# A conv, sort, attention and expert kernel on one core: the last image's two bodies merged into one, with own expert weights and four PSUM banks for its last half, and stores and small expert weights moved to ScalarE's queue

**Profiler page.** How to read it: one execution, slowest core, us unless ns; L and a number is a source line. 1 busy time by engine, 2 the same in 40 slices (tenths; PEclk the granted TensorE clock), 3 DMA queues, 4 the chain that set the end, 5 groups by cost and what they waited for, 6 DMA issues and landing times.

```text
span 4925.1 us, 59870 instructions
## 1 busy us (share of the span) xinstructions
PE 3975.1 (81%) x19410; PEld 2674.8 (54%) x19410; DVE 4278.7 (87%) x5380; ACT 2954.3 (60%) x7241; POOL 894.7 (18%) x580
## 2 busy tenths in 40 slices
PE   5747748989798988989798988989798987767587
PEld 3616424667456654567456654566456653545354
DVE  1098999999999999999999999999999999999521
ACT  4526526687467846687467846687467855555452
POOL 2317000242005300242005300242005210000000
PEclk8878869999899988999799988999799988978798
DMA  4314100232013210232013210232013210010001
GB/s 131 98 35 124 35 0 18 75 101 69 5 43 110 79 36 18 75 102 68 7 43 110 79 36 18 67 104 67 13 43 109 71 40 13 22 29 27 10 22 39
DMA packets 226079, 269.71 MB, mean 55 GB/s; under 512 B 26831, under 2 KB 188506, under 8 KB 225626
## 3 DMA queue, kind: packets, MB, share of 16 engines
q0 software_dynamic: 46080, 151.03, 10.6%
q1 hardware_dynamic: 179674, 114.65, 7.9%
HBM read 242.25 MB, written 23.34 MB: 54 GB/s over the span
## 4 chain that ended last, share of the span: by engine, by line
PE 38%; DVE 33%; issue 12%; ACT 9%; DMA 4%; POOL 3%; SPq 1%; DVEq 0%; another core or an unknown queue 0%; ACTq 0%; POOLq 0%
PE bank L597 6%; PE bank L1633 4%; PE bank L1628 4%; PE bank L1613 3%; PE bank L1298 3%; POOL gath L759 3%; DMA gath<-quads,idx 3%; DVE srt_b L873 2%; DVE srt_b L881 2%; DVE srt_a L796 2%; DVE srt_b L796 2%; PE bank L569 2%; PE bank L1225 2%; PE bank L1218 2%; DVE srt_a L893 2%
## 5 line engine op out<-in xcount | busy, mean ns | idle before, releaser
L759 POOL DMA_INDIRECT gath<-quads,idx x576 | 894.5, 1553 | 3083.4 <-DVE idx L722 2005.3
L597 PE MATMUL bank<-diag,gath 128*128 128x128 f32 x4608 | 612.4, 295 | 167.6 <-DMA gath<-quads,idx 166.8
L639 ACT ACTIVATE diag<-ident,w 128x128 f32<-128x128 f32 x2304 | 704.6, 393 | 20.3 <-DVE w L737 20.2
L597 PEld LDWEIGHTS bank<-diag,gath 128*128 128x128 f32 x4608 | 591.3, 210 | 203.1 <-DMA gath<-quads,idx 126.9
L1613 PEld LDWEIGHTS bank<-e2w,act 128*128 128x128 f32 (+1 forms) x3072 | 409.8, 198 | 161.7 <-issue 157.3
L1628 PE MATMUL bank<-mu_t,e2w 128*128 128x512 f32 (+1 forms) x768 | 424.0, 635 | 86.4 <-DMA e2w<-moe_w_t 39.9
L1633 PE MATMUL bank<-gated_u,e2w 128*128 128x512 f32 (+1 forms) x768 | 426.1, 638 | 34.2 <-DVE act L1713 31.9
L1713 DVE TENSOR_TENSOR act<-act,bank 128x512 f32<-128x512 f32 (+1 forms) x384 | 261.3, 680 | 180.0 <-PE bank L1633 159.5
L1613 PE MATMUL bank<-e2w,act 128*128 128x128 f32 (+1 forms) x3072 | 415.0, 282 | 1.6 <-DVE act L1713 1.6
L873 DVE TENSOR_TENSOR srt_b<-srt_a 128x1024 f32<-128x1024 f32 x192 | 351.3, 1830 | 1.2
L881 DVE TENSOR_TENSOR srt_b<-srt_a 128x1024 f32<-128x1024 f32 x192 | 351.0, 1828 | 0.0
(11 more groups left out here) (348 smaller groups left out, 8161.5 us busy)
## 6 DMA issues: line engine op xcount, KB each, us to landing
e2w<-moe_w_t SPq DMA_DIRECT2D x256, 170.5 KB
quads<-xn_tok SPq DMA_DIRECT2D x256, 64.0 KB
e1w<-L_ffn_w SPq DMA_DIRECT2D x256, 64.0 KB, 1.9
e2w<-moe_w_t SPq DMA_DIRECT2D x256, 64.0 KB
gath<-quads,idx POOLq DMA_INDIRECT x576
e2w<-moe_w_t SPq DMA_DIRECT2D x128, 42.5 KB
x_tok<-x SPq DMA_DIRECT2D x8, 512.0 KB, 4.1
out<-tm SPq DMA_DIRECT2D x16, 256.0 KB, 2.3
```

The source lines that it names most:

```text
L597: ins = T.matmul(FB[q % 2][:, k * P:(k + 1) * P], gath[:, g % 2, k, s * C:(s + 1) * C], diag[:, g % 2, 4 * k + s], start=(s == 0), stop=(s ...
L639: ins = SC.activation(diag[:, g % 2, n], ident[:], ACT.Copy, scale=w[:, n:n + 1])
L759: pool.indirect_dma_start(gath[:, g % 2, k], None, quads, bass.IndirectOffsetOnAxis(idx[:, TG * g + k:TG * g + k + 1], 0)).then_inc(sem["g ...
```

**Starting point.**

| | before |
|---|---|
| median of 3 runs, us | 4932.3 (4931.25 to 4941.95) |
| profiled execution, its own time / span, us | 4926.88 / 4925.1 |
| PE busy, us (share) | 3975.1 (81%) |
| VectorE busy, us (share) | 4278.7 (87%) |
| ScalarE busy, us (share) | 2954.3 (60%) |
| GpSimd busy, us (share) | 894.7 (18%) |

**Task.**

```
x = x + deformable_conv(group_norm(x))            # 9 taps, bilinear gather by learned offsets
x = x + top_ranks(corr(group_norm(x)))            # 1024x1024 correlation, each row sorted, 128 ranks kept
t = t + window_attention(ln(t))                   # windows of 4, 16 and 32 keys
t = t + moe_gelu(ln(t))                           # 8 experts of 128x128 and 128x128, top 2
t = t + ssm(ln(t))                                # conv of 4 taps, 8 heads, state 32
t = t + moe_silu(ln(t))                           # 8 experts of 128x341 (twice) and 341x128, top 2:
        h = silu(x @ w1.T) * (x @ w3.T);  y = h @ w2.T;  out = sum over e of gate_e * y_e
```

**Modification.**

- The drain body is gone. The late body now holds C of three half images (the last one too) and M of four, interleaved by new strings; the strings of the other bodies are new too.
- For the last half image M reads eight experts' weights from eight places of their own, in the sort's buffers `srt_a`, `srt_b` and `corr`, loaded once the last sort is over, and uses four PSUM banks (`FB` and two of `MB`) in place of two.
- An expert's weights are packed: one transfer in place of five for the second experts (`moe2_w_t`), one in place of two for the first (`moe1_w_t`).
- ScalarE's queue issues the 32 stores to `quads` (16 behind each half of the normalised image) and the first experts' weights.
- The zeroing of `quads` moves ahead of the constant loads, with a semaphore of its own.

```diff
+    DVE_late=(
...
+        "SCSSSSSSMSSCCMSSCCMSSSSSSSCMSSCMSSMSSCSSSCMCSSCMCSSCMSSSSMSSSSSMSSSSMSSSSSSSMSSCMSSCMSSSSSSSSCSS"
+        "SCMSSCMSSCMCSSCCMSSCMSSCMCSSSSCSSSMCSSCSSCMSSCMSSCCSSSSCSSCSSCSSMSSMSSSSMSSMSMSMSMSMCCMMCCMCCMCM"
+        "CMCCCCCCMMMMMMCCMMCCMCCCCCCCMCMCMCCCMCMCCMCCMMCMMMMMMMMMMMMMMMMMMMMMMMMMMMMMMMMM"
+    ),
...
-    DVE_drain=(
-        "MCMCMMMMMMCCCMCMCMCMMCCCCCCMMMCMCCCMCMCCCCMCMCCMCMCCMMCCMCCMCCMCMMMMMMMMMMMMMMMMMMMMMMMMMMMMMMMM"
-        "MMMM"
-    ),
...
-            e2_in0=80 * 4, e2_in1=80 * 4, gate_diag=E8, m_ps=7 * E8, m_sb=4 * E8, hh=3 * E8, y2_ps=3 * E8, out_sb=1,
+            e2_in0=16 * 4, e2_in1=16 * 4, gate_diag=E8, m_ps=7 * E8, m_sb=4 * E8, hh=3 * E8, y2_ps=3 * E8, out_sb=1,
...
-        n_loads = [0]
+        last_in = [ctx.enter_context(nc.semaphore(f"last_in{e}")) for e in range(E8)]
+        zeroed = ctx.enter_context(nc.semaphore("zeroed"))
+        n_loads, n_zeros = [0], [0]
...
                 sp.dma_start(dst[:], A[name]).then_inc(early, 16)
+            sp_zero_quads(sp)
...
-        def sp_F(sp, i):
+        def store_quads(act, i, h):
+
             q = quads.rearrange("(y x) (s c) -> y x s c", x=CELL, c=C)
-            for t in range(NT):
-                if t % 4 == 0:
-                    sp.wait_ge(sem["xn_tok"], img("xn_tok", i, t // 4 + 1))
-                    settle(sp)
-                if t == 0:
-                    sp.wait_ge(sem["gath0"], img("gath0", i, 0))
-                    settle(sp)
-                    sp.wait_ge(sem["gath1"], img("gath1", i, 0))
-                    settle(sp)
+            act.wait_ge(sem["xn_tok"], img("xn_tok", i, h + 1))
+            settle(act)
+            if isinstance(i, int) and i == 0 and h == 0:
+                act.wait_ge(zeroed, 16 * n_zeros[0])
+            if h == 0:
+                for k in range(2):
+                    act.wait_ge(sem["gath%d" % k], img("gath%d" % k, i, 0))
+                    settle(act)
+            for t in range(4 * h, 4 * h + 4):
                 for dy in range(2):
                     for dx in range(2):
                         there = q[ROWS * t + 1 - dy:ROWS * t + 1 - dy + ROWS, 1 - dx:1 - dx + WIDTH, 2 * dy + dx]
-                        sp.dma_start(there, xn_tok[:, t]).then_inc(sem["quad_out"], 16)
-                if t % 4 == 3:
-                    yield
+                        act.dma_start(there, xn_tok[:, t]).then_inc(sem["quad_out"], 16)
...
                 SC.activation(half4(xn_tok, h), FB[h][:], ACT.Identity).then_inc(sem["xn_tok"], 1)
                 yield
+                store_quads(act, i, h)
+                yield
             if isinstance(i, int) and i == 0:
                 yield from act_prep(act)
...
-        def sp_C(sp, i, h):
-            for e in range(E8):
-                if e >= E1_SLOTS:
-                    sp.wait_ge(sem["y1_ps"], unit("y1_ps", i, h, e - E1_SLOTS + 1))
-                else:
-                    sp.wait_ge(sem["y1_ps"], unit("y1_ps", i, h, 0))
-                settle(sp)
-                sp.dma_start(e1w[:, e % E1_SLOTS, 0], A["L2_ffn_w1"][e]).then_inc(sem["e1_in%d" % (e % E1_SLOTS)], 16)
-                sp.dma_start(e1w[:, e % E1_SLOTS, 1], A["L2_ffn_w2"][e]).then_inc(sem["e1_in%d" % (e % E1_SLOTS)], 16)
-                yield
+        def fetch_e1(act, e):
+
+            act.dma_start(e1w[:, e % E1_SLOTS].rearrange("p a c -> p (a c)"), A["moe1_w_t"][e]).then_inc(
+                sem["e1_in%d" % (e % E1_SLOTS)], 16)
...
 
         def act_C(act, i, h):
+            act.wait_ge(sem["y1_ps"], unit("y1_ps", i, h, 0))
+            settle(act)
+            for e in range(E1_SLOTS):
+                fetch_e1(act, e)
+            yield
...
+                if e + E1_SLOTS < E8:
+                    fetch_e1(act, e + E1_SLOTS)
...
+        def last_unit(i, h):
+            return isinstance(i, int) and i == IMGS - 1 and h == 1
+
+        def experts_w(i, h, e):
+
+            if not last_unit(i, h):
+                return e2w[:, e % 2]
+            size = 2 * HID + 3 * C
+            home = (srt_a, srt_b, corr)[e // 3][:].rearrange("p g n -> p (g n)")
+            return home[:, e % 3 * size:(e % 3 + 1) * size]
+
+        def wide_banks(i, h):
+
+            return (FB[0], FB[1], MB[0], MB[1]) if last_unit(i, h) else (MB[0], MB[1])
+
         def sp_M(sp, i, h):
             for e in range(E8):
-                sp.wait_ge(sem["y2_ps"], unit("y2_ps", i, h, max(0, 3 * (e - 1))))
+                if last_unit(i, h):
+                    sp.wait_ge(sem["ranked"], unit("ranked", i, h))
+                else:
+                    sp.wait_ge(sem["y2_ps"], unit("y2_ps", i, h, max(0, 3 * (e - 1))))
                 settle(sp)
-                sp.dma_start(e2w[:, e % 2, 0:HID], A["moe2_w1_t"][e]).then_inc(sem["e2_in%d" % (e % 2)], 16)
-                sp.dma_start(e2w[:, e % 2, W3:W3 + HID], A["moe2_w3_t"][e]).then_inc(sem["e2_in%d" % (e % 2)], 16)
-                for k, m in enumerate(HTILES):
-                    sp.dma_start(e2w[0:m, e % 2, W2 + k * C:W2 + (k + 1) * C],
-                                 A["moe2_w2_t"][e, k * P:k * P + m]).then_inc(sem["e2_in%d" % (e % 2)], 16)
+                arrived = last_in[e] if last_unit(i, h) else sem["e2_in%d" % (e % 2)]
+                sp.dma_start(experts_w(i, h, e), A["moe2_w_t"][e]).then_inc(arrived, 16)
...
+            X = wide_banks(i, h)
             pe.wait_ge(sem["m_utsb"], unit("m_utsb", i, h))
+            if last_unit(i, h):
+                pe.wait_ge(sem["corr_sb"], img("corr_sb", i))
...
-                e, k = divmod(n - 2, 7)
-                if n < 2:
+                if n < len(X):
                     return
+                e, k = divmod(n - len(X), 7)
...
-                        pe.wait_ge(sem["e2_in%d" % (e % 2)], unit("e2_in%d" % (e % 2), i, h, 80 * (e // 2 + 1)))
+                        if last_unit(i, h):
+                            pe.wait_ge(last_in[e], 16)
+                        else:
+                            pe.wait_ge(sem["e2_in%d" % (e % 2)], unit("e2_in%d" % (e % 2), i, h, 16 * (e // 2 + 1)))
                     bank_free(r)
-                    T.matmul(MB[r % 2][0:m, :], e2w[:, e % 2, k * P:k * P + m], mu_t[:], start=True, stop=True).then_inc(sem["m_ps"], 1)
+                    T.matmul(X[r % len(X)][0:m, :], experts_w(i, h, e)[:, k * P:k * P + m], mu_t[:], start=True, stop=True).then_inc(sem["m_ps"], 1)
                     yield
                     r += 1
...
-            body(IMGS, False, False, True)
-
-        def second_of(make, eng, i, sort, second):
-
-            if second and sort:
+
+        def second_of(make, eng, i, first, sort, second):
+
+            if second and not first:
+                return both(make(eng, i - 1, 1), make(eng, i, 0), make(eng, i, 1))
+            if second:
                 return both(make(eng, i - 1, 1), make(eng, i, 0))
-            if second:
-                return make(eng, i - 1, 1)
             if sort:
                 return make(eng, i, 0)
             return both()
 
-        def experts_of(make, eng, i, second):
-            return both(make(eng, i - 1, 0), make(eng, i - 1, 1)) if second else both()
+        def experts_of(make, eng, i, first, second):
+
+            if not second:
+                return both()
+            if first:
+                return both(make(eng, i - 1, 0), make(eng, i - 1, 1))
+            return both(make(eng, i - 1, 0), make(eng, i - 1, 1), make(eng, i, 0), make(eng, i, 1))
...
+    w2 = np.zeros((E8, len(HTILES) * P, C), np.float32)
+    w2[:, 0:HID] = a["L3_ffn_w2"].transpose(0, 2, 1)
+    w2 = w2.reshape(E8, len(HTILES), P, C).transpose(0, 2, 1, 3).reshape(E8, P, len(HTILES) * C)
+    packed = np.concatenate([a["L3_ffn_w1"].transpose(0, 2, 1), a["L3_ffn_w3"].transpose(0, 2, 1), w2], 2)
```

More of the change, by code:

```diff
@@ L45 @@
     SP_fill=(
-        "FFF"
+        "F"
     ),
@@ L55 @@
         "FFFFFFFFFFFFFFFFFFFFFFFFFFFFFFFFFFFFFFFFFFFFFFFFFFFFFFFFFFFFFFFFFFFFFFFFFFFFFFFFFFFFFFFFFFFFFFFF"
-        "FFFFFFFFFFFFFFFFFFFFFFFFFFFFFFFFFFF"
+        "FFFFFFFFFFFFFFFFFFFFFFFFFFFFFFFFFFFFF"
     ),
     SP_early=(
-        "CCCFFFCCCCC"
+        "F"
     ),
     ACT_early=(
-        "FFFFFFFFFFFFFFFFFFFFFFFFFFFFFFFFFFFFFFFFFFFFFFFFFFFFFFFFFFFFFFFFFFFFFFFFFFFFFFFFFFFFFFFFFFFFFFFF"
-        "FFFFFFFFFFFFFFCFFFFCCFFCFFCCCFFFFFCCFFFCCFCCFCCFFCCFFFFFFFFFFFFCCCCCCCCCCCCCCCCCCCCCCCCCCCCCCCCC"
-        "CCCCCCCCCCCCCCCC"
+        "CFFFFFFFFFFFFFFFFFFFFFFFFFFFFFFFFFFFFFFFFFFFFFFFFFFFFFFFFFFFFFFFFFFFFFFFFFFFFFFFFFFFFFFFFFFFFFFF"
+        "FFFFFFFFFFFFFFFFFCFFFFCCFFCFFCCCFFFFFFCCFFCCFCCFCCFFCCFFFFFFFFFFFFCCCCCCCCCCCCCCCCCCCCCCCCCCCCCC"
+        "CCCCCCCCCCCCCCCCCCC"
     ),
@@ L72 @@
         "SSSSSSSSSSSSSSSSSSSSSSSSSSSCSSCSSSSSSSSSSCCSSCCSSSSSFSSCFSSCFSSFSSSFCSSCSSCSSCSSCSSSCSSSSSSSSSSS"
-        "SSSSCSSCSSSSSSSSSSSCCSSCSSCSSCSSCCSSCSSCSSCSSSSSCSSSSCCSSSSCCSSSSCCSSSSCSSCSSCSSSSSSSS"
+        "SSSSSSCSSCSSSSSSSSSSSCSSCSSCSSCSSCSSCCSSCSSSCSSCSSSSCSSCSSCSSCCSSSSCCSSSSCSSCSSCSSSSSS"
     ),
     SP_full=(
```

(91 more changed lines are left out.)

**Predicted.** VectorE was taken to bound the steady bodies, but not the end behind the last sort. Gains of 5, 26 and 10 us less 4 us at the start gave 37 us, so 4895 us, range 4850 to 4930.

**After the run.** The kernel now needs 0.77% more time.

| | before | changed |
|---|---|---|
| median, us | 4931.8 | 4967.9 |
| ratio, 95% interval | | 1.0077 (1.0062 to 1.0092) |
| profiled span, us | 4925.1 | 4965.7 |
| end of the last sort, us | 4601.0 | 4692.5 |
| from there to the end, us | 324.1 | 273.2 |

The change makes the kernel slower by 0.77%. The two traces are split here at the end of the last sort: 91.5 us are lost ahead of it (4692.5 less 4601.0) and 50.9 us won behind it (324.1 less 273.2), so the span grows by 40.6 us in all.

The account below looks back on a forecast made before the run.

Parts of the forecast that it names:

- shift waits only: Steady bodies: packed weights and stores on another queue take no VectorE work out and only move waits; 5 us gain over the run.
- The way to slower: Steady images: half of ScalarE's two times 11 us issuing reaches VectorE in seven images; 4971 us, slower given 0.11.
- The start: Image 0: stores begin earlier on ScalarE's queue, but a weight's Exp and the gather's indices shift some 9 us; 4 us loss.
- The end: Behind the last sort: last half image's experts gain 26 us (121 to about 95), the stretch ahead of them some 10.
- The second half of the argument: Last half image's experts: four banks instead of two loosen the round between PE, ScalarE and VectorE; part of the 26 us.
- The stretch between: The 203 us after the last sort: experts of image 7's first half start before the sort ends; some 10 us gain.

**Why the prediction was wrong.**

The main cause of the slowdown: the 32 image stores per image, moved to ScalarE's queue, block ScalarE's own work for 22 us (10.5 and 11.4 us of issuing, with only a 0.6 us copy between), and behind them stands an Exp without which VectorE, the engine that bounds the steady images, can't go on. VectorE idles 16 us per image there. With the stores put back on SyncE this wait is gone and two others of VectorE shrink by about 4 us per image together: its idle time falls from 37.3 to 17.2 us per image. With only these stores put back on SyncE's queue the changed kernel took 4843.8 us instead of 4967.9; with only these stores moved to ScalarE (for all images but the first) the kernel before took 5047.2 us instead of 4933.8.

- **The steady images.** The forecast was that packed weights and stores on another queue "shift waits only" there, with a gain of 5 us over the run. This step failed, and it decided the sign: the stores' issuing did not only shift a wait, it made a new one of 16 us per image for VectorE. A steady image grew from about 556 to 570 us. The step rested on busy shares: with ScalarE busy 402.63 of 600 us, 22 us more of issuing seem to have room. But in the trace of the changed kernel ScalarE computes nothing while it issues: its next instruction starts 0.1 to 0.2 us after the last of 16 issues has ended (at 2600.92 and 2613.16 us). So free time elsewhere in the image does not help a step that stands right behind the stores. The trace of the kernel before holds what was needed to see this: the Exp started 9.7 us after the normalised image, and VectorE took its result 0.4 us after it was there, with only 24 us of idle time in the whole image.
- **The way to slower was named, with 4971 us for it, and given a chance of about one in ten.** It supposed that half of the 22 us reach VectorE: 75 us lost, less 36 us won at the end. The runs show nearly all of the 22 us: an image takes 549.7 us with the stores on SyncE and 570.1 with them on ScalarE, 20.4 us more, and under the old strings about 556 and 575.4 us. That 4971 us lies so near the measured 4967.9 is luck: both the loss (125.8 us up to the end of the last sort) and the gains beside it (85.2 us in all) were sized far too small, and the two errors cancel.
- **What else the change did to the steady images.** With the stores put back on SyncE an image takes 549.7 us against about 556 before, so the rest of the change (new strings, packed weights, first experts' weights on ScalarE) gains about 6 us per image, where 5 us in the whole run had been forecast. Among VectorE's waits the largest falls are in the one for PE's second product of the second experts (from 11.1 to 2.8 us in two images) and in the one for a copy of ScalarE's (from 10.9 to 2.0). Which of the three parts does it was not tried.
- **The start.** A loss of 4 us was forecast, from the Exp of a weight that comes behind the stores. That mechanism is right, but the term was too small: the first gather started 8 us later, and the first half image's sort ended 12.6 us later (480.7 us against 468.1). The 32 issues took 27.9 us there instead of 22.5, so the Exp came 13 us later and not 9. With the stores put back on SyncE the Exp came at 34.8 us and the first gather at 63.9, within 1.6 us of before.
- **The end.** 36 us were forecast (26 for the last half image's experts, 10 for the stretch ahead of them), 50.9 were measured. The last half image's experts went from 121 us to 89.7 (95 forecast), and the weight sets of their own that the forecast rested on are what carried it: with the weights through the shared slots again this stretch took 116.2 us. The forecast priced only PE's waits for weights (19.7 us before, none behind). PE's busy time fell too, from 90.41 to 77.60 us for the same 366 products, while its mean granted clock rose from 0.83 to 0.90; with the shared slots it was 86.77 us at 0.85. The two go together in these runs, and no run separates them. The second half of the argument failed: with two banks in place of four the stretch took 91.3 us, PE's waits were the same and none was for a bank, so the two more banks brought 1.6 us at most. The Trainium skill (Perfetto Trace Analysis, Matmul Optimizations) advises to use all eight PSUM banks for the most parallel work; these 1.6 us are what four in place of two brought here.
- **The stretch between** (203 us, C of the last half image beside the experts of the half image before it) shrank by 19.5 us, 10 were forecast, from experts that start before the sort has ended. Only their preparation did: all 48, 48 and 192 products of these experts stand behind the last sort in both traces, but norm and router now run ahead of its end, so the first of these products starts 4.3 us behind the sort instead of 15.2. That is 11 of the 19.5 us, about the size forecast. The rest was not split further; the stretch stays at 182 to 183 us with two banks and with shared slots, so neither does it.

The sum of what was measured: the stores cost 125.8 us up to the end of the last sort (4692.5 against 4566.7 us with them put back), the rest of the change gains 34.3 us up to there (4601.0 before against the same 4566.7), and the end gains 50.9 us. 125.8 less 34.3 less 50.9 is the 40.6 us by which the span grew.

**What to carry to other kernels.**

Here a DMA issue was an instruction in the stream of the engine whose queue took it. Before moving transfers to an engine that computes, count the issues, take the time of one from the trace (0.7 us here), and look at the trace for what the bounding engine needs from that engine in the time right behind the block. The engine's free share over a whole period does not answer that. Transfers that only need to land some time belong on an engine with nothing to deliver. Whether the stores could stay on ScalarE behind that Exp was not tried. And a change that bundles a good part with a bad one is best judged part by part: here the change without the moved stores took 0.982 of the time before, and with them 1.008.

**What the runs showed of the hardware that was not expected.**

- Issuing these stores takes about as long from either engine: a store of 64 KB took 0.69 us of SyncE's queue (median before) and 0.67 us of ScalarE's (median after), while a packed expert of 533 KB took 0.33 us of SyncE's queue (median after). So it is not the bytes that cost. The Trainium skill (Perfetto Trace Analysis, DMA Instruction — HWDGE (DVE, Sync)) says that the sequencer is free for its next instruction only once the descriptors are generated; the trace agrees, with ScalarE idle for 10.52 and 11.64 us behind 16 issues each.
- The time to start the transfers mattered here: 22 us of issuing per image, of which 20 lengthened the image. The Trainium skill (DMA: Bandwidth & Descriptors, Issuing engines are not separate DMA queues) says that starting transfers on several engines saves only the sequencer's time to start them, "which is usually small relative to the DMA itself". Here it was not small.
- At the start issuing was slower still: the two blocks of 16 took 14.47 and 13.38 us, against 10.54 and 11.35 us in a steady image. The first loads were under way then; that they are the reason is not shown.
